# The fourth tile of distances in every fourth head of a bump attention, moved to ScalarE

**Profile.** The page is one execution under the profiler, slowest core; times in us unless marked ns, Lnnn a source line. Parts: engine busy times, 40 slices in busy tenths (PEclk is TensorE's granted clock), DMA queues, the critical chain, the costliest instruction groups (busy, mean ns, idle before and its releaser), DMA issues.

```text
span 1326.8 us, 20038 instructions
## 1 busy us (share of the span) xinstructions
PE 1126.8 (85%) x7368; PEld 646.6 (49%) x7368; DVE 775.0 (58%) x2016; ACT 614.6 (46%) x1072; POOL 351.6 (26%) x743
## 2 busy tenths in 40 slices
PE   6949567879789999979988866879789999988996
PEld 5935332254344567744455432234344467764455
DVE  3654689974694411388346589984586331159544
ACT  2015246825247643316843535744327843323862
POOL 3041220234424200034504114025424400032520
PEclk9678758979899999989998967998879999999999
DMA  7032000031520000070024100022430000043011
GB/s 259 1 82 45 11 0 0 4 92 29 145 58 2 3 0 1 9 184 2 3 64 107 37 10 0 1 59 57 104 98 4 2 4 1 0 113 80 3 34 48
DMA packets 48791, 58.22 MB, mean 44 GB/s; under 512 B 16589, under 2 KB 41789, under 8 KB 48190
## 3 DMA queue, kind: packets, MB, share of 16 engines
q1 hardware_dynamic: 47830, 56.46, 16.0%
q10 hardware_dynamic: 864, 0.48, 0.1%
HBM read 35.26 MB, written 20.87 MB: 42 GB/s over the span
## 4 chain that ended last, share of the span: by engine, by line
PE 59%; DVE 23%; ACT 5%; issue 4%; DMA 4%; POOL 4%; SPq 1%; ACTq 0%; POOLq 0%; DVEq 0%
PE banks L1651 10%; PE banks L1661 10%; PE banks L1466 5%; PE banks L1454 5%; DVE sb_rmax L1596 5%; PE banks L1441 4%; ACT sb_arena L1317 2%; PE banks L476 2%; DVE sb_arena L1386 2%; PE banks L952 2%; POOL sb_rstd L467 2%; PE banks L471 2%; PE banks L942 2%; PE banks L1262 1%; DVE sb_st L448 1%
## 5 line engine op out<-in xcount | busy, mean ns | idle before, releaser
L1596 DVE TENSOR_REDUCE sb_rmax<-banks 128x1 f32<-128x512 f32 (+3 forms) x352 | 205.5, 637 | 64.8 <-PE banks L1443 64.0
L1525 ACT ACTIVATE sb_arena<-banks 128x512 f32<-128x512 f32 x320 | 173.2, 596 | 99.0 <-PE banks L1454 97.4
L1441 PE MATMUL banks<-sb_arena,sb_qs 128*128 128x512 bf16 (+3 forms) x512 | 130.2, 325 | 36.2 <-DVE sb_rmax L1596 19.2
L466 POOL TENSOR_SCALAR sb_var<-sb_mv 128x4 f32<-128x4 f32 x40 | 10.2, 255 | 546.5 <-DVE sb_mv L451 546.5
L1661 PEld LDWEIGHTS banks<-sb_w,sb_arena 128*128 128x128 f32 x1024 | 127.8, 192 | 41.6 <-issue 38.3
L1554 POOL TENSOR_SCALAR_AFFINE_SELECT sb_arena<-sb_arena 128x256 f32<-128x256 f32 x256 | 98.0, 407 | 171.3 <-ACT sb_arena L1525 170.9
L1716 ACT ACTIVATE sb_arena<-banks,sb_b 128x512 f32<-128x512 f32 x128 | 84.0, 685 | 126.9 <-PE banks L1651 126.4
L1775 DVE SCALAR_TENSOR_TENSOR sb_xall<-banks,sb_region,sb_xall 128x128 f32<-128x128 f32 x160 | 44.5, 344 | 162.8 <-PE banks L1661 162.8
L1317 ACT ACTIVATE sb_arena<-banks,sb_negmax 128x512 f32<-128x512 f32 x192 | 115.1, 715 | 44.9 <-PE banks L1262 30.0
L1661 PE MATMUL banks<-sb_w,sb_arena 128*128 128x128 f32 x1024 | 129.3, 275 | 1.6 <-ACT sb_arena L1716 1.5
L1651 PE MATMUL banks<-sb_ft,sb_w 128*128 128x512 f32 x256 | 128.0, 604 | 0.0
(11 more groups left out here) (290 smaller groups left out, 1912.5 us busy)
## 6 DMA issues: line engine op xcount, KB each, us to landing
sb_qs<-q_scratch SPq DMA_DIRECT2D x32, 288.0 KB, 4.9
q_scratch<-sb_region SPq DMA_DIRECT2D x16, 384.0 KB, 2.6
sb_arena<-k_scratch SPq DMA_DIRECT2D x16, 288.0 KB, 7.0
sb_arena<-in_chosen SPq DMA_DIRECT2D x8, 514.0 KB, 4.0
sb_w<-in_w SPq DMA_DIRECT2D x2, 2048.0 KB
q_scratch<-sb_region SPq DMA_DIRECT2D x16, 256.0 KB, 2.2
sb_qs<-q_scratch SPq DMA_DIRECT2D x32, 96.0 KB, 2.4
k_scratch<-sb_region SPq DMA_DIRECT2D x8, 384.0 KB, 2.7
```

The source lines that it names most:

```text
L1441: nc.tensor.matmul(o[:, i * kl:(i + 1) * kl], L.qs[:, h // 2, t * 128:kl], L.ks[:, key_of(h), 0:kl], start=(i == 0), stop=False)
L1525: nc.scalar.activation(L.probs[:, u % SLOTS, :], bank_of(SELF_ORDER, ring, ("key", u)), ACT.Exp)\
L1596: nc.vector.tensor_reduce(L.rmax[:, t, g * GROUP + h0:g * GROUP + h0 + nh], bank_of(SELF_ORDER, ring, ("max", step))[:, 0:nh * kl] .rearra ...
```

**Timings so far.**

| | before |
|---|---|
| median of 3 runs | 1333.35 us |
| range of the runs | 1330.24 to 1344.09 us |
| profiled execution | 1328.69 us |
| its span | 1326.8 us |
| TensorE busy | 1126.8 us (85%) |
| VectorE busy | 775.0 us (58%) |
| ScalarE busy | 614.6 us (46%) |
| GpSimd busy | 351.6 us (26%) |

**Computes.**

```python
z_k, z_q = k @ Wproj.T, q @ Wproj.T              # (B, T, H): one number per head and token
bw = softplus(log_bandwidth) + 1e-4              # per head
out[i] = sum_j max(0, 1 - |z_q[i] - z_k[j]| / bw) * v[j] / T
```

**Patch.** For the last head of each group of four (heads 3, 7, 11 and 15) ScalarE makes all four tiles of distances from the spread bank; the difference product and the VectorE reduction of that head are left out. The other heads are as before. The counts of the semaphores follow, with `hats(h)` as the number of VectorE steps before head h. The order strings of all five engines are made anew for the changed program; only the first one is shown.

```diff
@@ -157,7 +157,7 @@
            "down_picked": 1, "down": 1, "hid": 1, "filled": 1, "up_picked": 1, "y": 1, "res": 1},
     "BU": {**_LN, "turned": 1, "ft": 1, "k": 1, "k32": 1, "q": 1, "q32": 1, "q_split": 1, "staged": 1 + G, "v": 1, "values": 1,
 
-           "filled": 1, "masks": 1, "spread": H, "raw": H, "dist": H, "hat": 2 * H, "pv": H, "osb": G, "y": 1, "res": 1},
+           "filled": 1, "masks": 1, "spread": H, "raw": H - G, "dist": H, "hat": 2 * H - G, "pv": H, "osb": G, "y": 1, "res": 1},
     "S0": {**_SELF, "k_edged": EDGES},
     "M0": {**_MOE, "up": E * NB, "hid": E * NB, "down": E + 1, "acc": E + 1},
     "S1": _SELF,
...
-    "dd2c16d37fc10553fc016cbf806667fe482a1bdf821c1fe015c3fc05a650",
+    "8faa46dc1ff10592fe01687fc06a67fe112b2eb7421c3ee019c7bc0566700",
...
@@ -1227,6 +1227,12 @@
 
 
 
+        def by_tensor(h):
+            return h % GROUP < GROUP - 1
+
+        def hats(h):
+            return 2 * h - h // GROUP
+
         def bump_tensor(pe, L, p):
             b0, b1_, b2_, b3 = L.banks
             yield
@@ -1250,14 +1256,14 @@
                 if j == 0:
                     pe.wait_ge(*p.at("staged", 2 + g))
                 if h:
-                    pe.wait_ge(*p.at("hat", 2 * h - 1))
+                    pe.wait_ge(*p.at("hat", hats(h) - (1 if j else 2)))
                 nc.tensor.matmul(b1_, L.zkey[:, j, :], L.zquery[:, g, :], start=True, stop=True)\
                     .then_inc(L.sem("raw"), 1)
 
             def weighted_values(h):
                 if h % GROUP == 0:
                     pe.wait_ge(*(p.at("osb", h // GROUP) if h else p.at("values", 1)))
-                pe.wait_ge(*p.at("hat", 2 * h + 2))
+                pe.wait_ge(*p.at("hat", hats(h + 1)))
                 for kb in range(T):
                     i = nc.tensor.matmul(b0[kb * VW:(kb + 1) * VW, :], L.bumps[:, kb, h, :],
                                          L.dist[h % 3][:, kb, :], start=(h % GROUP == 0), stop=(h % GROUP == GROUP - 1))
@@ -1275,7 +1281,7 @@
                 if h + 2 < H:
                     yield
                     spread(h + 2)
-                if h + 1 < H:
+                if h + 1 < H and by_tensor(h + 1):
                     yield
                     differences(h + 1)
                 if h:
@@ -1313,7 +1319,7 @@
                 act.wait_ge(*p.at("spread", h + 1))
                 if h >= 3:
                     act.wait_ge(*p.at("pv", h - 2))
-                for kb in range(T - 1):
+                for kb in range(T - 1 if by_tensor(h) else T):
                     i = nc.scalar.activation(L.dist[h % 3][:, kb, :], (b2_, b3)[h % 2], ACT.Abs,
                                              bias=L.zk[:, kb, h:h + 1])
                 i.then_inc(L.sem("dist"), 1)
@@ -1374,15 +1380,17 @@
             i.then_inc(L.sem("staged"), 1)
             z_query(0)
             for h in range(H):
-                yield
-                dve.wait_ge(*p.at("raw", h + 1))
-                if h >= 3:
-                    dve.wait_ge(*p.at("pv", h - 2))
-                nc.vector.tensor_reduce(L.dist[h % 3][:, 3, :], b1_.unsqueeze(2), AX, ALU.max,
-                                        apply_absolute_value=True).then_inc(L.sem("hat"), 1)
+                if by_tensor(h):
+                    yield
+                    dve.wait_ge(*p.at("raw", h - h // GROUP + 1))
+                    if h >= 3:
+                        dve.wait_ge(*p.at("pv", h - 2))
+                    nc.vector.tensor_reduce(L.dist[h % 3][:, 3, :], b1_.unsqueeze(2), AX, ALU.max,
+                                            apply_absolute_value=True).then_inc(L.sem("hat"), 1)
                 yield
                 dve.wait_ge(*p.at("dist", h + 1))
-                dve.wait_ge(*p.at("hat", 2 * h + 1))
+                if by_tensor(h):
+                    dve.wait_ge(*p.at("hat", hats(h) + 1))
                 nc.vector.tensor_scalar(L.dist[h % 3], L.dist[h % 3], bw[:, 1, h:h + 1], bw[:, 1, h:h + 1],
                                         ALU.min, ALU.subtract).then_inc(L.sem("hat"), 1)
                 if 1 <= h < G:
```

More of the change, by code:

```diff
@@ L180 @@
-    "7e479c7fdef6b1080000000400b0ff75efc180dbb5cfd36e9bc70f8e726b9f073753e7667db3a9c39dc8800004028019157d"
-    "52afa3ca9b26b90c899e1b8237c0a81b5fbffc093cf3d1b6baf2acc9fa5a4b3b71595dbdf18797f4ac94f709000004100005"
-    "f6fcb415088303a8",
+    "9455c0f9d8ffffdd3e248858a9bcdfffd67f5bf5e880000000010bb7afef3d6b162f2d18be80811037ffd7dfff10fb840c45"
+    "754bff3ffbf9100000020001a3ee7bffc0073f4b5f4de6f638eb4d25b62d33af0fcb3d6ef29bf16a5040000409400556f894"
+    "e7a2f7aae0f0641e696cb0bc08683b1fffd340eaee6ba6bb59e3a755516e6f8765e1f6f999ebb19dce2508000020200017eb"
@@ L183 @@
+    "e9d00d83ebfdbffffffecd4e17de47ff3fc240000080800000413f6def7d7e1cf2e5483e022100f379ff9f7ff9266166107e"
+    "ebf6ffff91000000001000e0fee77ff000fd3cf1db7739a64f74d8d55bb6a533fcadd7cc8e945db42000011024500d7d3ca5"
+    "c8e98f4459523f991a356360550b67ffe9a83ba756bad6d6d8e9b3d344deac63f43fdf3caf9c547d1c12000008100005fafc"
+    "b55ec8e42014c8108",
     "ACT":
-    "17932eea8f6be51d39feded3800002ebb72ec5624666ae983efd656f6dfac00081deb3b43b9c1b6a43cab64cb5753b5b7d79"
-    "9001020b469b15654a76c5a15314fdb8ebafba03c599ace9dacdd9fc6e300080107bc03b9ffcdbeaf78dd37c00208008f67b"
@@ L186 @@
-    "597508bad975dafc9659edeb9800002562f56fad3c534d8e8a6665d9b673e7afd0c0080c1a4e23b52b9198c6a2ab163ddc9f"
-    "36bc38d572a379cf3376fcc1d0010021eea00",
+    "a2d3377ec502fe8dd9fe9f77000008ed7755ab290cab48bc7fafca957f3f400040b59fd9f2af85452ba4b6496b5d9ceafdb6"
+    "50010806d3243df4b218d7105f7f33070fb372ae4699a5b6aeadd579ed300080017ec01f4fefeff7ae5ed58c00101020f57b"
+    "71d608de0efc8b437fb5cfbeb000000fc301eee73f21f238ea6b332f6a76db7af82008048c9b44aab9a3694b21dd398c8cdd"
+    "d7f15746674a6bf86deafabc20020009fb8020",
@@ L188 @@
     "POOL":
-    "43f1b1caaf43c2efef294535fb26c58e5b41d7a2b76f4f72d0a4010007c5f796e4e6e6f5b4096cb4ec3f6f472cb94800001f"
-    "318ba27e8743bf3cf2f928eb48ea0ee2be52c6bf5b9baf11400100377667f2356f279947987e2ae239fab797c1100000540",
+    "8af1b1cb1f46c4bff416c82bfcfc93bc4a693dd4ac2feb7c5a0c80000ec9518af5fff60a0feb6d13787f4ebc4f4b0400001f"
+    "238bc4f68b437f3300fcc6ffb32187f1dcd3b03bf61fea382002003ef7e1e862b75aa83ea76dc0f2eb3bbaef082000004150",
     "DVE":
-    "038eb39067f47f7ad8bec355136499093fa8d527a7b6fc5a4d4c66a491905ce7de9cde447414e670fea9661a0037cbfbfa12"
@@ L193 @@
-    "162aac74cad28001fc866177b617cbffdb5412c92ab295ab10007f807ece87ffed5fbe2c59fd850a2c00511caaee3db7c9a2"
-    "d6b114641a81bf9ed55ea2c1e5507b9310b18d083df4fef25203c6ab8966b18002fc16c34bfa1797ffbc126d22ccca53acc0"
-    "007f813f900",
+    "1226b7c067f47ffb6456b94f5e0e91143782e527976df85a91665aa6222ce7ddcbbc6b96a4c4988962c1a8e837e5fefa4035"
+    "4aad54cac94001fc16932bee87c5fffb9805932a9b1aaa60007f882fce87fbef6ffb79ba0785000006dd1ccad2fadf45695a"
+    "51190aa33f3bd17bfe06fe382580981602b03dfa7bf89812b2565a66b50001fc8741d3ee27aafff0fa1514aa565a6b20007f"
@@ L196 @@
+    "813e9f4d0600",
 }
```

**After the run.** New time over old: 0.992, so faster.

Over 20 runs of each kernel on the same chips, the changed kernel takes 1325.66 us (median; 1318.35 to 1330.23) and the kernel before 1336.82 us (1325.29 to 1345.89). The ratio is 0.992, with a 95% interval of 0.9895 to 0.9945: 0.8% faster, 11.2 us by the medians. The profiled execution of the changed kernel took 1326.22 us and that of the kernel before 1328.69 us, so the pair of traces shows only 2.5 us of it. The traces are used here for where time goes inside a stage, and the runs for how much there is.

What follows compares the result with a forecast made beforehand. The prediction took VectorE to bound the bump stretches, ScalarE close behind. From 1333.35 us it took off 4 us, 40% of VectorE's 10.9 us, with no sign for the new order: 1329 us, between 1316 and 1344.

Steps and rivals of the forecast that it cites:

- That the stage is limited by VectorE, with ScalarE close behind: In the two bump stretches VectorE is the tightest engine: busy 29.93 of 30 us from 210 to 240, ScalarE 26.64.
- The terms, 10.9 us off VectorE and 11.5 us onto ScalarE: Bump stretches, 16 of 64 heads: 16 reductions of 683 ns leave VectorE, 16 activations of 719 ns go onto ScalarE.
- That 40% of the 10.9 us, 4 us, comes back, as ScalarE limits where both lanes are in their heads: Bump stretches: 4 us of VectorE's saving shortens the kernel; where both lanes are in their heads, ScalarE limits.
- That the new order shifts the rest either way and has no sign of its own: All engines, every stage: the new instruction order can shift the remaining time by some microseconds either way; no sign given.
- The way to the other side, with ScalarE as the limit and the order against it, at 1348 us: Both bump stretches: ScalarE's 11.5 us all land on the chain, no VectorE time won, order costs more; slower by over 1%: 0.16.

**Why the prediction was right, and which terms were off.**

The change made the kernel 0.8% faster (1336.82 to 1325.66 us, ratio 0.992, 0.9895 to 0.9945). The main cause is the two parts together, inside the two stretches of the bump stage: VectorE, the limit there, has 14 to 15 us less to do, and only the new order of the pieces in these stretches lets that reach the end. With the tile moved and the new order in those two stretches alone the kernel takes 1320.15 us, 0.9854 of before. With the tile moved and the old order everywhere it takes 1336.7 us, 1.0024 of before; and with the old order put back in those two stretches alone, 1344.33 us, 1.0066. The granted clock doesn't explain it: among executions at a mean granted clock of 0.900 to 0.905 (1 is full speed), the 16 of the changed kernel took 1320.61 to 1330.23 us, the 6 of the moved tile with the old order 1334.25 to 1346.43 us, and the 8 of the kernel before that ran with those 6, 1334.55 to 1345.66 us.

- **That the stage is limited by VectorE, with ScalarE close behind.** This held. One more activation for every fourth head in the old kernel lengthened the bump stretches by 2.1 us of 240 only, and the ratio was 1.0009, so ScalarE had room. In the changed kernel ScalarE is busy 10.00 of 10 us from 225 to 235 us, where 8.6 to 9.3 us had been seen before. What it costs then isn't settled: with the fourth tile left out of ScalarE's work, the stretches fall from 230.5 to 224.3 us, but 5.6 of these 6.2 us are in the second stretch, which ran at a granted clock of 0.79 instead of 0.74; and the moved tile with the new order in the stretches alone, with all its activations, took 226.0 us, only 1.7 us more.
- **The terms, 10.9 us off VectorE and 11.5 us onto ScalarE.** The first was sized right (the group of reductions went from 43.1 to 32.0 us, 11.1 us less). The second was too high: it took the mean duration of an activation, 719 ns, for its cost, but activations in a row overlap (fifteen in a row took 8.78 us in the kernel before, 585 ns each). The group's busy time rose by 9.0 us for 16 more; by 124.1 us for 208, one costs 597 ns. The Trainium skill, "ScalarE: Activation LUTs", section "What ACT_TABLE_LOAD costs", says that activations back to back overlap by about 93 ns; the trace agrees, with 695 ns (median duration before) against 115.1 / 192 = 599 ns.
- **That 40% of the 10.9 us, 4 us, comes back, as ScalarE limits where both lanes are in their heads.** This is the term that was mis-sized. The kernel gained 11.2 us by the medians. The bump stretches are 9.7 us shorter in the changed kernel (240.2 to 230.5 us), and 14.1 us shorter with the new order used only there (226.0 us). In that last kernel VectorE has 13.9 us less to do (208.9 to 195.0 us) and idles 31 us as before, so that all of it comes back. It is more than the 11 us of the reductions, because VectorE's 64 clamp instructions (the min and subtraction over all four tiles) took 5.4 us less: fewer of them ran long beside a GpSimd instruction (below). By the run with the fourth tile left out, ScalarE as a second limit cost 6.2 us or less, as far as one pair of traces shows it.
- **That the new order shifts the rest either way and has no sign of its own.** This step failed, in two ways. Inside the bump stage the order is what the gain hangs on: with the same code, it decides between 0.9854 and 1.0024. The prediction counted the moved tile and the order as separate terms, and neither does anything by itself (1.0024 for the tile with the old order, 1.0013 for the new order with the old code). Outside the bump stretches no gain or loss by the new order is shown. The first stages are shorter with it in every trace (156.5 to 162.3 us in four traces, against 164.6 to 167.3 us in four with the old order there), and the last ones are mostly longer (438.1 to 444.3 us against 433.2 to 440.7 us). All the time outside the stretches is 1086.3 to 1097.3 us with the new order and 1086.6 to 1096.1 us with the old one. The ratio of 0.9854 with the old order outside, against 0.992, doesn't show a loss either: its interval takes in 0.992, and the quotient of its two medians is 0.991.
- **The way to the other side, with ScalarE as the limit and the order against it, at 1348 us.** It didn't come about, but it is near: the moved tile with the new order outside the bump stretches and the old one inside took 1344.33 us, 1.0066 of before. ScalarE is not at its limit there, though; it idles 37.9 us ahead of its activations, against 24.7 us in the changed kernel and 44.9 us before.

The predicted 1329 us was set against a median of 1333.35 us of three runs. Over 20 runs the kernel before is at 1336.82 us, so the gain was 11.2 us where 4.4 us had been forecast. That 1329 us came within 3.3 us of the measured time is partly luck: the start was 3.5 us too low, which made up for half of the missing gain. Two points stay open. Which property of the new order makes the inputs of the activations ready in time isn't known: in the first stretch it takes the lanes' heads in turn where the old one has runs of two or three, but not in the second, and no run changes the order on one engine alone. And an order made for the old code as carefully as the new one was for the new code wasn't tried, so part of the gain might be had without moving the tile.

**What to carry to other kernels.**

Where each engine follows a fixed order of pieces, work taken off the limiting engine turns into its idle time until the order is made anew: here 10 us less work on VectorE gave 13 us more idling and no gain, and the same code with its pieces reordered in that stage gave 1.7% by the ratios (1.0024 and 0.9854), with an uncertainty of about 1%. So price such a change together with its order, compare the idle time of the limiting engine in the stage rather than its busy share, and test the two parts alone, both ways. An order that is new everywhere is worth cutting at the points where both orders have done the same pieces: the order of the changed stage alone carried the whole gain here. And set such a difference against how far single traces of the same pieces lie apart (3.0 and 4.5 us in the two stretches here, up to 9.4 us outside them).

**What the runs showed of the hardware.**

One VectorE clamp instruction of 128x2048 f32 from SBUF to SBUF takes 1345 ns as the median, but 3.80 us at 199.28 us in the kernel before, where two GpSimd instructions ran at the same time. The timeline of VectorE and of GpSimd there (start us, us):

```profile
199.28 3.80 DVE L1386 TENSOR_SCALAR sb_arena<-sb_arena,sb_bw 128x2048 f32<-128x2048 f32 x1
```

```profile
199.28 0.97 POOL L1334 TENSOR_SCALAR sb_mask<-sb_mask 128x308 f32<-128x308 int32 x1
200.20 1.80 POOL L1329 MEMSET sb_arena<- 128x2048 f32 x1
```

In the changed kernel the worst one took 2.24 us, and the GpSimd instruction was the slower one in its place: the same memset took 2.94 instead of 1.80 us beside a VectorE instruction that took 1.97 us, where the same instruction took 0.40 us at 185.40 us:

```profile
191.26 2.94 POOL L1335 MEMSET sb_arena<- 128x2048 f32 x1 [1.21 <-DVE sb_xall L457]
```

```profile
192.37 1.97 DVE L1372 TENSOR_SCALAR sb_qs<-sb_k,sb_zmask 128x512 bf16<-128x512 bf16 x1
```

In the kernel before, five of the 64 clamps took over 1.9 us, 14.0 us in sum; in the changed kernel two did, 4.2 us in sum; and each of the seven ran beside a GpSimd instruction. Counted above the 1345 ns of the median, that is 7.3 us before and 1.5 us after, which accounts for the group's way from 92.5 to 87.1 us. The clamp of 3.80 us stands in all three traces with GpSimd's old order in the bump stretches, and in the five with its new one the longest took 2.24 us. It is not the main cause: with the old order in the bump stretches alone, VectorE is as little busy in them (194.3 us), and the kernel is slower than before. The Trainium skill, "GPSIMD Engine Reference", section "Specifications", says that GpSimd shares its SBUF interfaces with VectorE and that they contend when VectorE's instruction is in a 2-port mode or has two SBUF inputs; the clamps, with one tensor input in SBUF, may fit the first of these. The 3.80 us agree with it in kind, and no run here took the GpSimd instructions away.
